# Second attention of an audio tower: router's logits as columns of two products, the bias by a row of ones, and two passes moved to ScalarE

**Profile.** How to read it: one execution, slowest core, us unless ns; L and a number is a source line. 1 busy time by engine, 2 the same in 40 slices (tenths; PEclk the granted TensorE clock), 3 DMA queues, 4 the chain that set the end, 5 groups by cost and what they waited for, 6 DMA issues and landing times. The chain is left out here.

```text
span 3039.3 us, 58371 instructions
## 1 busy us (share of the span) xinstructions
PE 2490.6 (82%) x18212; PEld 1845.7 (61%) x18213; DVE 1496.3 (49%) x5080; ACT 1208.8 (40%) x3215; POOL 948.2 (31%) x1135
## 2 busy tenths in 40 slices
PE   3689888989898889513599999998688778858998
PEld 1466666666666667413366665565366666648998
DVE  3667766667676775368122222222255665541211
ACT  1566666666676667205111111110144444421111
POOL 1111111111111111007354544553456665531222
PEclk8799999999999999756799999999788997869999
DMA  3333333222222222000233323334100000016664
GB/s 102 64 50 58 58 54 63 54 53 51 52 52 52 52 44 44 26 0 1 66 78 72 76 53 76 79 76 118 20 14 29 29 28 28 28 50 173 171 173 129
DMA packets 137014, 189.42 MB, mean 62 GB/s; under 512 B 48733, under 2 KB 108982, under 8 KB 136513
## 3 DMA queue, kind: packets, MB, share of 16 engines
q1 hardware_dynamic: 79909, 146.42, 20.8%
q0 software_dynamic: 54848, 33.49, 5.8%
q10 hardware_dynamic: 2008, 6.53, 0.6%
HBM read 137.03 MB, written 49.93 MB: 62 GB/s over the span
## 5 line engine op out<-in xcount | busy, mean ns | idle before, releaser
L543 ACT ACTIVATE prob<-added,nmax 125x375 f32<-125x375 f32 x576 | 350.7, 609 | 104.1 <-DVE nmax L659 79.3
L551 ACT COPY pT<-psT 125x375 f32<-125x375 f32 x576 | 266.6, 463 | 184.5 <-PE psT L426 182.9
L1281 ACT ACTIVATE sg_sb<-psS 128x375 f32<-128x375 f32 x192 | 92.9, 484 | 595.7 <-PE psT L1244 595.7
L426 PE MATMUL psT<-ident,prob 125*125 125x125 f32 x1728 | 306.4, 287 | 14.2 <-ACT pT L551 14.1
L426 PEld LDWEIGHTS psT<-ident,prob 125*125 125x125 f32 x1728 | 259.7, 192 | 74.8 <-issue 42.4
L659 DVE CUSTOM_DVE_ANT_0 added<-psS,rel 125x375 f32<-125x375 f32 x384 | 209.5, 546 | 144.6 <-issue 125.1
L1304 DVE TENSOR_TENSOR hid<-sg_sb,psT 128x375 f32<-128x375 f32 x192 | 104.9, 546 | 345.3 <-ACT sg_sb L1281 345.3
L682 DVE SCALAR_TENSOR_TENSOR conv<-xin,wdw,conv 96x750 f32<-96x750 f32 x192 | 196.8, 1025 | 27.9 <-ACT conv L557 25.5
L418 PE MATMUL psS<-kst,qst 96*125 96x375 bf16 x384 | 129.0, 336 | 88.6 <-DMA kst<-qk_dram 54.1
L1191 POOL DMA_INDIRECT h_dram<-yo,idx x96 | 191.9, 1999 | 28.2 <-issue 28.2
L1256 PE MATMUL psM<-wd_sb,hid 128*125 128x192 f32 x1152 | 191.5, 328 | 0.0
(11 more groups left out here) (309 smaller groups left out, 5584.4 us busy)
## 6 DMA issues: line engine op xcount, KB each, us to landing
wi<-in_wi_dram SPq DMA_DIRECT2D x56, 576.0 KB, 4.7
qk_dram<-qkp SPq DMA_DIRECT2D x32, 421.9 KB, 3.7
qst<-qk_dram SPq DMA_DIRECT2D x96, 140.6 KB, 7.2
kst<-qk_dram SPq DMA_DIRECT2D x96, 140.6 KB, 7.8
xr<-xs_dram SPq DMA_DIRECT2D x56, 194.0 KB, 4.1
wd_sb<-in_wd_dram SPq DMA_DIRECT2D x16, 576.0 KB, 6.9
xin<-in_x_dram SPq DMA_DIRECT2D x16, 567.0 KB, 9.6
wg_sb<-in_wg_dram SPq DMA_DIRECT2D x16, 384.0 KB, 3.8
```

The lines of the kernel that those rows point to most:

```text
L426: mm = pe.transpose(psT[0:TT, u % 2, kt * 128:kt * 128 + TT], prob[:, u % RING, kt * TT:(kt + 1) * TT], ident[0:TT, 0:TT])
L543: act.activation(prob[:, u % RING, :], added[:, u % 3, :], ACT.Exp, bias=nmax[:, u % 3:u % 3 + 1], scale=-1.0, accum_out=psum_row[:, u:u + ...
L551: act.copy(pT[:, u % PT_RING], turned_bank(u)).then_inc(pt_done, 1)
```

**Timings so far.**

| | before |
|---|---|
| median of three runs, us | 3052.11 |
| the profiled execution's own time, us | 3041.07 |
| its span, us | 3039.3 |
| granted TensorE clock, mean of the span | 0.909 |
| TensorE busy, whole span | 2490.6 us (82%) |
| VectorE busy, whole span | 1496.3 us (49%) |
| ScalarE busy, whole span | 1208.8 us (40%) |
| GpSimd busy, whole span | 948.2 us (31%) |

**Computes.**

```python
h = h + _L1_attn_ref(_layernorm(h), ...)
h = h + _L1_ffn_ref(_layernorm(h), ...)

def _L1_attn_ref(x, w_qkv, w_proj, b_proj):
    N, B, D = x.shape                                   # 16, 375, 192
    xb = jnp.transpose(x, (1, 0, 2))
    qkv = xb @ w_qkv.T
    ...
    scores0 = jnp.einsum('bhqd,bhkd->bhqk', q[:, :, :1], k) * scale
    attn0 = jax.nn.softmax(scores0, axis=-1)
    out0 = jnp.einsum('bhqk,bhkd->bhqd', attn0, v)
    vn = v / jnp.maximum(jnp.linalg.norm(v, axis=-1, keepdims=True), EPS)
    scores_vv = jnp.einsum('bhqd,bhkd->bhqk', vn[:, :, 1:], vn) * scale_vv
    attn_vv = jax.nn.softmax(scores_vv, axis=-1)
    out_vv = jnp.einsum('bhqk,bhkd->bhqd', attn_vv, v)
    out = jnp.concatenate([out0, out_vv], axis=2)
    ...
    out = out @ w_proj.T + b_proj

def _L1_ffn_ref(hidden_states, router_w, wi, wo):
    logits = x @ router_w                               # 8 experts
    probs = jax.nn.softmax(logits, axis=-1)
    p, e_idx = jnp.max(probs, axis=-1), jnp.argmax(probs, axis=-1)
    ...                                                 # each token goes to its expert, times p
```

**Patch.** The router's weights become 8 more columns of the product for keys and of the projection's product. The logits of a row are then the sum of the projection's 8 columns, which hold the attention's part and the bias's, and of the input's part, 8 columns that come out of the keys' product normalised and are multiplied back by the inverse of the scale; a term with the difference of the two means (`rise`) and the weights' column sums (`ncs`) makes up for the means. A short preamble forms the combined weights with three products. The projection's bias is a 97th row of its weights, with a row of ones under the turned operand, and GpSimd no longer adds it. The normalised row is still formed, but is no longer turned or multiplied in this loop. ScalarE copies the turned values out of PSUM instead of VectorE, forms the lifted copy from PSUM as well, and squares the values from PSUM instead of GpSimd. Tokens are held in eight slots instead of two, and the exponent takes its sum with it.

```diff
-XS_W = 388
+XS_W = 396
...
-C_H, C_P, C_V = D, 2 * D, 2 * D + 1
+C_H, C_Z, C_P, C_V = D, 2 * D, 2 * D + NR, 2 * D + NR + 1
+DZ = D + NR
...
-        self.wkv = sb("wkv_sb", [DH, 2, 2 * D])
-        self.wp1 = sb("wp1_sb", [DH, 2, D])
-        self.bp1 = sb("bp1_sb", [128, D])
+        self.wkv = sb("wkv_sb", [DH, 2, 2 * D + NR])
+        self.wp1 = sb("wp1_sb", [DH + 1, 2, DZ])
+        self.wp1n = sb("wp1n_sb", [DH, 2, D + 1])
...
-        hin = sb("hin", [128, 2, D])
-        hb1 = sb("hb1", [128, 4, D])
-        sta, mva, rsa = sb("sta", [128, 6]), sb("mva", [128, 2]), sb("rsa", [128, 1])
+        hin = sb("hin", [128, RR, DZ])
...
-            def load(i, r):
-                sp.dma_start(hin[:, r % 2, :], d["h3"][:, bass.ds(i * S8, S8), :]).then_inc(h_in[r % 2], 16)
+            def load(i, slot):
+                sp.dma_start(hin[:, slot, 0:D], d["h3"][:, bass.ds(i * S8, S8), :]).then_inc(h_in[slot], 16)
 
             load(0, 0)
 
             def step(i, s, a, b, e, c, dd):
-                r = s % 4
                 if a:
 
-                    ge(sp, hb_d, i)
-                    ge(sp, xn_d, i)
-                    load(i + 1, (r + 1) % 4)
+                    ge(sp, h4_d, i - 6)
+                    load(i + 1, (s + 1) % RR)
...
+            pool.memset(oT[:], 1.0)
...
-                    pool.wait_ge(xn_d, i + 1)
-                    ge(pool, h4_d, i - 3)
...
-                    pool.tensor_tensor(hb1[:, r, :], hin[:, r % 2, :], bp1[:], ALU.add).then_inc(hb_d, 1)
...
-                    pool.wait_ge(v_d, i + 1)
-                    ge(pool, s0_d, i)
-                    pool.tensor_tensor(prod[:].rearrange("p (h e) -> p h e", e=HD), va[:, r, :, 0:HD], va[:, r, :, 0:HD], ALU.mult).then_inc(sq_d, 1)
-
                     pool.wait_ge(ss_d, i + 1)
                     pool.tensor_tensor(rn[:], ssm[:], mh[:], ALU.pow)
                     pool.drain()
+                    pool.wait_ge(v_d, i + 1)
...
+            two(M1[0:DH + 1, 0:NR], lambda k: wp1n[:, k, 0:DH + 1], lambda k: wr[:, k, :])
+            two(M1[0:DH, NR:2 * NR], lambda k: wp1n[:, k, DH + 1:D + 1], lambda k: wr[:, k, :])
+            two(M1[:, 2 * NR:3 * NR], lambda k: ones[0:DH, :], lambda k: wr[:, k, :]).then_inc(ready["pre"], 1)
+            pe.wait_ge(pre_d, 1)
...
-                if dd:
-                    pe.wait_ge(row_d, i - 4 + 1)
-                    ge(pe, x3_d, i - 4)
-                    pe.wait_ge(v_d, min(i, TL) if isinstance(i, int) else i)
-                    pe.wait_ge(k_d, min(i, TL) if isinstance(i, int) else i)
-                    turn2(M0[:, 256:512], row[:, (s + 4) % RR, :]).then_inc(ready["x3"], 1)
...
-                    ge(pe, x3_d, i - 4 + 1)
-                    two(M0[:, 0:2 * D], lambda k: xT[:, k, :], lambda k: wkv[:, k, :]).then_inc(ready["kv"], 1)
+                    two(M0[:, 0:2 * D + NR], lambda k: xT[:, k, :], lambda k: wkv[:, k, :]).then_inc(ready["kv"], 1)
...
-                if dd:
-                    pe.wait_ge(x3_d, i - 4 + 1)
-                    if b:
-                        pe.wait_ge(d0_d, i - 1 + 1)
-                    else:
-                        pe.wait_ge(lg_m, i - 4)
-                        pe.wait_ge(lg_e, i - 4)
-                        if grouped(i - 1, s + 7):
-                            pe.wait_ge(put_read, i - 5)
-                    if grouped(i, s):
-                        places(i - 8, s)
-                    two(O1[:, 0:NR], lambda k: x3T[:, k, :], lambda k: wr[:, k, :]).then_inc(ready["lg"], 1)
+                if dd and grouped(i, s):
+                    pe.wait_ge(d0_d, min(i, TL) if isinstance(i, int) else i)
+                    places(i - 8, s).then_inc(ready["pl"], 4)
...
-                    two(O0[:, 0:D], lambda k: oT[:, k, :], lambda k: wp1[:, k, :]).then_inc(ready["pj"], 1)
+                    two(O0[:, 0:DZ], lambda k: oT[0:DH + 1 - k, k, :], lambda k: wp1[0:DH + 1 - k, k, :]).then_inc(ready["pj"], 1)
...
-                if dd:
-                    act.wait_ge(ready["x3"], i - 4 + 1)
-                    ge(act, ready["lg"], i - 4)
-                    act.copy(x3T[:].rearrange("p k n -> p (k n)"), M0[0:DH, 256:512]).then_inc(x3_d, 1)
...
-                    act.wait_ge(vt_d, i - 1 + 1)
+                    act.wait_ge(ready["vt"], i - 1 + 1)
                     ge(act, ready["sc"], 2 * (i - 1))
-                    act.activation(vnL[:].rearrange("p g n -> p (g n)"), vnT[:].rearrange("p g n -> p (g n)"), ACT.Identity, bias=lift[:, 1:2],
+                    act.copy(vnT[:].rearrange("p g n -> p (g n)"), O1[:, 0:NG * 128]).then_inc(vt_d, 1)
+                    act.activation(vnL[:].rearrange("p g n -> p (g n)"), O1[:, 0:NG * 128], ACT.Identity, bias=lift[:, 1:2],
                                    scale=lift[:, 0:1]).then_inc(vl_d, 1)
                 if a:
                     act.wait_ge(ready["kv"], i + 1)
+                    ge(act, ss_d, i)
+                    act.activation(sq[:], M0[:, DZ:DZ + D], ACT.Square).then_inc(sq_d, 1)
                     ge(act, ready["av"], i - 3)
-                    act.copy(va[:, r, :, 0:HD], M0[:, D:2 * D].rearrange("p (h e) -> p h e", e=HD)).then_inc(v_d, 1)
+                    act.copy(va[:, r, :, 0:HD], M0[:, DZ:DZ + D].rearrange("p (h e) -> p h e", e=HD)).then_inc(v_d, 1)
                     ge(act, s0_d, i)
-                    act.copy(ksb[:], M0[:, 0:D]).then_inc(k_d, 1)
+                    act.copy(ksb[:], M0[:, 0:DZ]).then_inc(k_d, 1)
...
-                    act.activation(er[:], O1[:, 0:NR], ACT.Exp, bias=nlm[:]).then_inc(lg_e, 1)
+                    act.activation(er[:], zs[:], ACT.Exp, accum_out=es[:]).then_inc(lg_e, 1)
...
+            dve.wait_ge(ready["pre"], 1)
+            dve.tensor_copy(wp1[:, 0, D:DZ], M1[0:DH + 1, 0:NR])
+            dve.tensor_copy(wp1[0:DH, 1, D:DZ], M1[0:DH, NR:2 * NR])
+            dve.tensor_scalar(ncs[:], M1[:, 2 * NR:3 * NR], -1.0, None, ALU.mult)
+            dve.drain().then_inc(pre_d, 1)
...
+                    dve.tensor_tensor(rise[:], mvc[:, 0:1], mva[:, (s + 4) % RR, 0:1], ALU.subtract)
...
-                    for q in range(4):
-                        dve.tensor_tensor(PT[:, p, q, :, 0:S8],
-                                          M1[:, 0:H].rearrange("p (g r) -> p g r", r=4)[:, :, q:q + 1].broadcast_to([128, NG, S8]),
-                                          mask[:].unsqueeze(1).broadcast_to([128, NG, S8]), ALU.mult)
+                    dve.tensor_tensor(PT[:, p, :, :, 0:S8],
+                                      M1[:, 0:H].rearrange("p (g r) -> p r g", r=4).unsqueeze(3).broadcast_to([128, 4, NG, S8]),
+                                      mask[:].unsqueeze(1).unsqueeze(1).broadcast_to([128, 4, NG, S8]), ALU.mult)
...
-                    dve.wait_ge(ready["vt"], j + 1)
-                    ge(dve, ready["sc"], 2 * j)
-                    dve.tensor_copy(vnT[:].rearrange("p g n -> p (g n)"), O1[:, 0:NG * 128]).then_inc(vt_d, 1)
-
+                    dve.wait_ge(vl_d, j + 1)
...
-                    dve.tensor_reduce(ss[:], prod[:].rearrange("p (h e) -> p h e", e=HD), AX.X, ALU.add)
+                    dve.tensor_reduce(ss[:], sq[:].rearrange("p (h e) -> p h e", e=HD), AX.X, ALU.add)
...
-                    dve.tensor_tensor(prod[:], M1[:, 0:D], ksb[:], ALU.mult)
+                    dve.tensor_tensor(prod[:], M1[:, 0:D], ksb[:, 0:D], ALU.mult)
+                    dve.reciprocal(ir1[:], rsa[:, s % 2:s % 2 + 1]).then_inc(u_d, 1)
                     dve.drain()
+                    dve.tensor_scalar(hin[:, s, D:DZ], ksb[:, D:DZ], ir1[:], None, ALU.mult)
                     ge(dve, ready["vt"], i)
...
-                    dve.wait_ge(ready["lg"], j + 1)
                     ge(dve, lg_e, j)
-                    dve.tensor_reduce(nlm[:], O1[:, 0:NR], AX.X, ALU.max, negate=True)
+                    dve.scalar_tensor_tensor(out=z4[:], in0=ncs[:], scalar=rise[:], in1=row[:, q, C_Z:C_Z + NR],
+                                             op0=ALU.mult, op1=ALU.add)
                     dve.drain()
-                    dve.tensor_scalar(eqm[:], O1[:, 0:NR], nlm[:], 0.0, ALU.add, ALU.is_equal).then_inc(lg_m, 1)
+                    dve.tensor_reduce(nlm[:], z4[:], AX.X, ALU.max, negate=True)
+                    dve.drain()
+                    dve.tensor_scalar(zs[:], z4[:], nlm[:], rsc[:], ALU.add, ALU.mult).then_inc(lg_m, 1)
+                    dve.tensor_scalar(eqm[:], z4[:], nlm[:], 0.0, ALU.add, ALU.is_equal)
...
-                    dve.wait_ge(lg_e, j + 1)
-                    dve.tensor_reduce(es[:], er[:], AX.X, ALU.add)
                     dve.drain()
                     dve.tensor_tensor(so_far[:, (q + 1) % RR, :], so_far[:, q, :], hot8[:, q, :], ALU.add).then_inc(count_d, 1)
+                    dve.wait_ge(lg_e, j + 1)
                     dve.reciprocal(row[:, q, C_P:C_P + 1], es[:]).then_inc(p_d, 1)
                     if grouped(i, s):
+                        dve.wait_ge(ready["pl"], i - 4)
...
```

(94 more changed lines are left out.)

**Predicted.** No engine is full in the second attention's loop; a chain going round once a step bounds it. Cutting it gives 52 us, loading ahead and a shorter queue 19 us, together about 70 us: 2982 us, range 2945 to 3020.

**Outcome.** The kernel now needs 2.9% less time.

The kernel after takes 2963.16 us, the median of four runs (2960.6 to 2964.53), against 3053.21 us of the kernel before, timed alongside: a ratio of 0.9709 with a 95% interval of 0.9689 to 0.9729, 90 us less.

The account below looks back on a forecast made before the run.

Parts of the forecast that it names:

- The change cuts the chain twice: Second attention's loop: TensorE no longer turns the normalised row (1.20 us idle); ScalarE squares from PSUM (VectorE waits 1.61 us).
- the sum: Loop step at full clock: 9.60 - 1.61 = 8.0 us, 0.5 us back for a new wait, so 8.5 us.
- The first cut: Second attention's loop: TensorE no longer turns the normalised row, whose lateness kept it idle for 1.20 us.
- three terms: Full-clock step: 9.60 us, less VectorE's 1.61 us wait, plus 0.5 us for a new wait, giving 8.5 us.
- The new wait for ScalarE's two passes: Loop step: VectorE waits while ScalarE passes twice over the turned values before their last columns may be read; 0.5 us.
- hardly changes: VectorE in the loop: loses a 0.56 us copy and a sum, gains five or six small operations on eight columns.
- loading further ahead and a shorter queue: Tokens' loads and TensorE's queue: 0.4 us of the mean step's 0.95 us excess over full clock, 19 us in all.
- The way to lose: TensorE's clock stays as in the 0.80 stretch, the loop gains nothing, 3055 us; chances same 0.06, slower 0.05.
- the stretch of before at 0.80: Kernel before: 330 matmuls where a stretch at 0.99 holds 399, a step longer by a fifth, 8.5 us becoming 10.3.
- its own numbers: Losing case in the loop: a 10.3 us step plus one more new wait of 0.4 us, kernel 3055 us.
- The two sizes: Gains per loop step: 1.1 us from the shorter full-clock step, 0.4 us from loading ahead and a shorter TensorE queue.

**Why the prediction was right, and which of its steps were wrong.**

The prediction was 2982 us in a range of 2945 to 3020; 2963.16 us lies inside, and faster was forecast. The main cause was named: TensorE no longer waits for the normalised row of one tile, the residual sum after its second normalisation, before it turns (transposes) the tokens of the next. It is shown from both sides. In the kernel before, with that wait alone cut by turning the row of the tile before, which was ready, the kernel took 2969.55 us against 3052.38 us; the amount of work stayed the same, though the logits are then those of another tile and tokens may go to other experts. In the kernel after, with the row turned in its step again, it took 3060.52 us, more than the 3044.38 us of the kernel before timed alongside; with the very same work on the row of the tile before, 2974.39 us. In the loop of the second attention, from the first to the last of GpSimd's 47 powers, the wait costs 88 us (504.4 with it, 416.4 without) and the work some 10 (406.4 in the kernel after).

How it works is read in the traces: TensorE stood 59.0 us idle on the row in the loop of before. Behind the row stood the turn of tokens that had long been ready (normalised at 2401.80, turned at 2410.45), and VectorE waited for what came of them, 84.9 us for the squares and 28.3 us for the turn itself. The Trainium skill, PSUM — Partial Sum Buffer, section "Engine vs sequencer instructions", says that matmuls start and complete in program order, so ready ones don't overtake a waiting one; the trace agrees, with the tokens' turn at 2414.77 in the kernel after, 1.24 us ahead of the row's end at 2416.01, once the row's turn no longer stands in front.

- "The change cuts the chain twice", by the row and by the squares, and the sum then takes VectorE's whole wait of 1.61 us off a step without saying which cut pays. The first cut carries most of it. With the squares put back on GpSimd the kernel after took 2975.33 us, 12 us more (some 21 us by the ratios to the kernel before timed alongside each); with the row's wait cut alone, and GpSimd still squaring, VectorE's wait for the squares shrank from 84.9 to 30.5 us. Most of it was not GpSimd's time but the late start of all that came before it. The move still saves a link: the Trainium skill, Trainium Kernel Development and Optimization, section "Key Constraints", says that GpSimd cannot access PSUM, so it needs the copy first. No run here tests that; in the kernel before GpSimd squares ScalarE's copy and waited 114.2 us of the loop for it.
- The step at full clock was to be 8.5 us and was 7.96 us, 0.5 us less, from three terms. The new wait for ScalarE's two passes was given 0.5 us and is 0.28 us in that step (25.8 us in 46 steps, 0.56 us, in the mean). The wait of VectorE ahead of the next tokens' normalisation, which the sum left out, fell from 0.45 to 0.30 us: in the loop the 28.3 us for the late turn became 3.8, but 17.6 us for GpSimd's power of the tokens' variance came in their place. And what VectorE does outside its waits fell from 7.07 to 6.90 us.
- VectorE's own work "hardly changes": this held but for the 0.2 us just named. It was busy 282.66 us in 480 us before, 6.2 us in a step of 10.55 us, and 271.44 us in 400 us after, 6.0 us in a step of 8.83 us.
- That loading further ahead and a shorter queue would give back 0.4 us of the 0.95 us by which the mean step exceeds the one at full clock failed. The excess is 8.83 - 7.96 = 0.87 us after. The long waits of VectorE ahead of the tokens' statistics were no loads: with tokens in eight slots instead of two there are still three (10.4 us in all; 8.8 us before), and a load lands 2.4 us after its issue in the median. They come once in the eight steps of the loop's body, 86 and 92 us apart before; what they are stays open.
- The way to lose, a clock that stays low, did not come: the granted clock between 2200 and 2600 us was 0.88 before and 0.91 after. Its price was also read too high: the stretch of before at 0.80, with 330 matmuls in place of 399, holds one of those long waits of VectorE (2.87 us, up to 2507.09), so not all of the fifth by which a step was to grow is the clock's. And its own numbers, 10.7 us against 10.55 in 47 steps, give some 3059 us and not 3055.

The two sizes missed in opposite directions, 0.5 us too little and 0.3 us too much a step, so that the total came out near is in part luck: 1.5 us a step were forecast, and the traced loop gained 1.72 us, 78.8 us in all.

One thing the prediction did not see: apart from the cut, the change costs as long as the chain is intact. With the row turned in its step and the squares on GpSimd, but the other parts kept, the kernel took 3096.57 us against 3044.38 us, 53.4 us of the loop or 1.16 us a step. At full clock its step is 10.24 us, 0.64 us longer than before, and 0.62 of them lie in one place: from the sum of squares to the residual sum VectorE takes 3.15 us in place of 2.53, because the logits now take three small operations more there. The rest of the step is as long as before (7.09 and 7.07 us). The other half of the 1.16 us came with a lower granted clock, 0.80 between 2200 and 2600 us in place of 0.88; no run took it apart from the rest.

**What to carry to other kernels.**

In a pipelined loop on engines with a fixed order, look for an instruction that waits for the newest result and stands ahead of instructions whose operands are old. Here one such turn on TensorE, two transposes of some 0.3 us each, made a loop of 416 us one of 504 us by its wait alone. The longest wait of VectorE (on GpSimd's squares, 84.9 us) may only be where a delay from further up comes out; follow it back before making the engine it names faster. To price a wait apart from its work, give the same instruction an operand that is ready a step earlier.

**What the runs showed of the hardware that was not expected.**

With the wait went a lower clock of TensorE. In the kernel after with the row turned again, and so with the same turns, copies and products, the granted clock from 2200 to 2600 us was 0.85 when the row was turned in its step and TensorE stood idle on it, and 0.94 when the row of the tile before was turned, which was ready; each is a mean of the two levels, 1.2 and 2.4 GHz. In the kernel before it rose in the same way, from 0.88 to 0.94, when the wait alone was cut. These are the rows of the first pair, idle first:

```profile
2200.00:2600.00 400.00, 333.81 (x2799) 253.35 (x2799) 221.34 (x975) 200.83 (x537) 189.93 (x279) 0.85 0.07 24
```

```profile
2200.00:2600.00 400.00, 365.26 (x3386) 279.99 (x3386) 264.27 (x1183) 241.53 (x646) 232.91 (x336) 0.94 0.09 29
```

The wait adds 1.3 us to the shortest common step (9.7 against 8.4 us) but 1.91 us to the mean step (88.0 / 46). That the difference is the clock's is argued from these rows; no run held the clock and the wait apart. The kernel that turns the ready row has more work for TensorE than the kernel after, and yet was granted more clock, 0.94 against 0.91, and lost only 10 us of the loop.
